# First batches of an attention and experts kernel: batch 0's keys made by VectorE and ScalarE, GpSimd's and ScalarE's later work put in another order

## The chip, the cores and the metric

The kernel runs on one core of one Trainium2 chip. The metric is the device time of one execution in microseconds, taken as the median of several runs. The engines are TensorE (PE: matmuls and transposes; PEld: its weight loads), VectorE (DVE), ScalarE (ACT), GpSimd (POOL) and SyncE (SP), which here only starts DMAs. Each engine works through its own list of instructions in order, and semaphores tie the lists together.

## The reference

The input x has 8 batches of 128 tokens with 256 features, the context 8 batches of 128 tokens with 64 features. Two residual steps are computed:

```python
x = x + xattn(layernorm(x), ctx, ctx)   # 32 query heads of 8, 8 key heads, keys and values are the context itself
x = x + ffn(layernorm(x))

# xattn: scores = einsum("bkgsd,bktd->bkgst", q, k) / sqrt(8); softmax over t; out = weights @ v
# ffn:   s = sigmoid(xf @ Wr.T + br)
#        the 4 best of 8 groups of experts (by the sum of their two best), then the 6 best experts, gates scaled to 2.5
#        sum over experts of gate * (relu(xf @ W1[e].T)**2 @ W2[e].T), 32 experts of width 128
#        + relu(xf @ Ws1.T)**2 @ Ws2.T   (the shared part, width 256)
```

Everything is in float32. To keep its precision in TensorE's faster type, the kernel splits operands into a rounded part ("hi") and a remainder ("lo") and multiplies both.

## The kernel before, in words

The work goes in this order: the first norm of all batches, attention batch by batch (8 batches), the second norm and the router, then 34 experts (2 of them are the shared part). The change touches what happens before and during attention of batches 0 to 3.

For a batch b the queries are normalized on VectorE (`queries`, L847) and put into `qsplit`, which holds four terms per head: rounded, remainder, rounded again, and a term for the shift of the softmax (the negated row maximum of the scores). TensorE turns `qsplit` by four transposes per half (`queries`, L334), ScalarE copies the result to `qT` (`copy_queries`, L595). The keys lie in `k_pad`: for each of four key heads a copy of the key terms that is zero but in that head's 32 rows. Scores (L347) are eight matmuls of 128x512 into two banks of PSUM. VectorE takes the maximum of each (`maxima`, L887). GpSimd rounds the maxima into the fourth term (`shifts`, L1171), TensorE turns the half again (`shifted_queries`, L361), ScalarE copies it (`copy_shifted`, L601), and TensorE computes the scores once more, transposed and with the shift inside (`shifted_scores`, L371); ScalarE takes the exponential (`weights_of`, L606), and eight matmuls multiply by the values (L382).

TensorE's list interleaves two batches: `attention` (L402) has for n in 0 to 7 a score of batch b, a shifted score of batch b - 1, and in fixed places the transposes of the other steps. For batch 0 the second half of the query is turned after score 2 and batch 1's first half after score 3. ScalarE's list (L622) has the exponentials of batch b - 1 with the copies between them.

The keys are made of three terms. ScalarE rounds them (`k_hi_of`, L712, first instruction) and scales them with `coef` (its second), GpSimd adds the third part (`key_parts`, L1230). For batches 0 and 1, GpSimd then multiplies with `own` into `k_pad` (`keys`, L1187). For later batches SP fills `k_pad` by DMAs (`fill_keys`, L257), which wait for `key_parts` and, for the tile of batch 2, for a clearing on GpSimd (L1255). `KEY_PARTS` makes five parts: batch 0, batch 1, batches 2 and 3, 4 and 5, 6 and 7.

Before attention, TensorE runs `WARM_UP` matmuls on zeros (L439). The first norm of batches 0 and 1 is computed by VectorE but for the power -0.5, which GpSimd does (L1195), followed by a Newton step on VectorE (L839); for batches 2 to 7 power and Newton step are GpSimd's (`power_and_newton`, L1200). ScalarE's list before batch 1 is: keys of batches 0 and 1, the two roundings of batch 1's query (L729), batch 0's two copies, the three later key parts, four weight roundings (`w1_hi_of`, `w2_hi_of`), the copy of batch 1's query, the copy of batch 0's shifted query. GpSimd's is: the power, keys of batch 0, the remainder of batch 1's query (L1251), keys of batch 1, power and Newton of the later batches, then the shifts of batch 0 with the clearing and the later key parts between.

Of the kernel before, what the change touches and what calls it, by code (L numbers as in the profile page):

```python
# [14 lines left out]
F32 = mybir.dt.float32  # L15
# [5 lines left out]
P = 128  # L21
B = 8
# [4 lines left out]
HD = 8  # L27
KV4 = 4
KVH = KV // KV4
WARM_UP = 32  # L30
KEY_TILES = 3
HEADS = KV * GROUP
TERMS = 4
# [28 lines left out]
def xattn_moe_kernel(nc, x_in, krep_in, v_in, w1_in, w2_in, wr_in, br_in, consts_in, fold_in, out):  # L62
    ctx = ExitStack()
    with ctx:
# [3 lines left out]
        def sem(name):  # L68
            return ctx.enter_context(nc.semaphore(name))
# [96 lines left out]
        cleared, zeros_ready = sem("cleared"), sem("zeros_ready")  # L166
        k_hi_ready, k_less_ready, k_terms_ready, k_pad_ready = (
            sem("k_hi_ready"), sem("k_less_ready"), sem("k_terms_ready"), sem("k_pad_ready"))
        k_pad_cleared = sem("k_pad_cleared")
        k_pad_filled = [[sem(f"k_pad_filled{n}_{half}") for half in range(KVH)] for n in range(KEY_TILES)]  # L170
        q_norm_ready, q_hi_ready, q_lo_ready, q_split_ready = (sem("q_norm_ready"), sem("q_hi_ready"), sem("q_lo_ready"),
                                                               sem("q_split_ready"))
# [160 lines left out]
        def _(pe):  # L333
# [13 lines left out]
            def scores(b, p, n):  # L347

                half, g = divmod(n, GROUP)
                tile = b % KEY_TILES  # L350
                if g == 0 and b < EARLY:
                    pe.wait_ge(k_pad_ready, KVH * b + half + 1)
                elif g == 0:
                    pe.wait_ge(k_pad_filled[tile][half], 16 * KV4 * ((b - EARLY) // KEY_TILES + 1))
                if g == 0:
                    pe.wait_ge(t1_copied, FILLS * b + half + 1)
                wait_reuse(pe, s_reduced, KV * b + n - 1)
                pe.matmul(ps[:, n % 2, :], qT[p][:, half, g, :], k_pad[tile][:, half, :, :].rearrange("p k t -> p (k t)"),  # L358
                          start=True, stop=True).then_inc(s_done, 1)
# [42 lines left out]
            def attention(b):  # L402

                p = b % 2
                for n in range(KV):
                    scores(b, p, n)
                    if b > 0:
                        shifted_scores(b - 1, 1 - p, n)
                    if n == (0 if b > 0 else 2):
                        queries(b, p, 1)  # L410
                    if b > 0 and n == 1:
                        shifted_queries(b - 1, 1 - p, 1)
                    if b > 1 and n == 2:
                        values(b - 2, 1)
                    if b < B - 1 and n == (7 if b in (1, 2) else 3):
                        queries(b + 1, 1 - p, 0)
                    if b > 1 and n == 4:
                        turn_values(b - 2)
                    if n == (5 if b > 0 else 6):
                        shifted_queries(b, p, 0)  # L420
                    if b > 0 and n == 6:
                        values(b - 1, 0)
                    if b == B - 1 and n in (3, 7):
                        pe.wait_ge(t1_copied, FILLS * B)
                        turn_tokens(n // 4)
# [165 lines left out]
        def _(act_eng):  # L591
# [14 lines left out]
            def weights_of(b, ns):  # L606

                for n in ns:
                    if n % KV4 == 0:
                        wait_reuse(eng, pv_done, KVH * b - 1 + n // KV4)  # L610
                    eng.wait_ge(st_done, KV * b + n + 1)
                    eng.activation(probs[:, n, :], ps[:, 2 + n % 2, :], ACT.Exp, scale=SOFTMAX_SCALE).then_inc(probs_ready, 1)  # L612

            def values_of(b):

                wait_reuse(eng, att_turned, b)
                eng.wait_ge(pv_done, KVH * (b + 1))
                eng.activation(attT[:, :], ps[:, 5, :], ACT.Copy).then_inc(attT_ready, 1)
# [7 lines left out]
            def attention(b):  # L626

                p = b % 2
                weights_of(b - 1, range(0, 1))
                copy_queries(b, p, 1)  # L630
                weights_of(b - 1, range(1, 2))
                copy_shifted(b - 1, 1 - p, 1)
                weights_of(b - 1, range(2, 3))
                if b > 1:
                    values_of(b - 2)
                weights_of(b - 1, range(3, 4))
                if 2 < b < B - 1:
                    copy_queries(b + 1, 1 - p, 0)
                if b == B - 1:
                    xT_hi_of(0)  # L640
                weights_of(b - 1, range(4, 5))
                if b == 2:
                    q_hi_of(1)
                weights_of(b - 1, range(5, 6))
                copy_shifted(b, p, 0)
                weights_of(b - 1, range(6, KV))
                if b in (1, 2):
                    copy_queries(b + 1, 1 - p, 0)
                    q_hi_of(0 if b == 1 else 2)
                if b == B - 1:  # L650
                    w1_hi_of(0, 0)
                    xT_hi_of(1)
# [59 lines left out]
            def k_hi_of(n):  # L712

                first, end = KEY_PARTS[n]
                eng.wait_ge(k_loaded[0 if first < EARLY else 1], 16)
                eng.activation(k_hi[:, first:end, :], krep[:, first:end, :], ACT.Copy).then_inc(k_hi_ready, 1)
                eng.wait_ge(consts_loaded, 16)
                eng.wait_ge(k_hi_ready, n + 1)
                eng.activation(k_parts[:, first:end, :], k_hi[:, first:end, :].bitcast(F32), ACT.Copy, scale=coef) \
                   .then_inc(k_less_ready, 1)  # L720

            eng.wait_ge(cleared, 1)
            eng.activation(warm[:, :], qsplit[0][:, 0, 3, 0:1], ACT.Exp)
            for n in range(EARLY):
                k_hi_of(n)
            eng.wait_ge(q_norm_ready, 2)
            eng.wait_ge(cleared, 2)
            for term in (0, 2):
# [1 line left out]
                               ACT.Copy).then_inc(q_second_hi_ready, 1)  # L730
            for f in range(FILLS):
                copy_queries(0, 0, f)
            for n in range(EARLY, len(KEY_PARTS)):
                k_hi_of(n)
            for j in (-2, -1):
                w1_hi_of(0, j)
                w2_hi_of(0, j)
            copy_queries(1, 1, 0)
            copy_shifted(0, 0, 0)
            for b in range(1, B):  # L740
# [85 lines left out]
        def _(dve):  # L826
# [47 lines left out]
                last = dve.bn_aggr(ln_mv[0][:, b, :], ln_stat[:, b, :])  # L874
            link(last)
            variance(0, slice(0, EARLY)).then_inc(var_ready, 1)
            newton(0, slice(0, EARLY), 1, ln1_ready)
            dve.wait_ge(ln1_ready, 1)
            queries(0)
# [277 lines left out]
        def _(pool):  # L1157
# [39 lines left out]
                pool.wait_ge(var_ready, count)  # L1197
                return pool.tensor_tensor(ln_rstd[n][:, bs], ln_var[:, bs], minus_half[:, bs], ALU.pow)  # L1198

            def power_and_newton(n, bs, count, steps, ready):  # L1200

                y, v, t = ln_rstd[n][:, bs], ln_var[:, bs], ln_t[:, bs]
                power(n, bs, count).then_inc(pool_step, 1)
                pool.wait_ge(pool_step, steps + 1)
                pool.tensor_tensor(t, y, y, ALU.mult).then_inc(pool_step, 1)
                pool.wait_ge(pool_step, steps + 2)
                pool.tensor_tensor(t, t, v, ALU.mult).then_inc(pool_step, 1)
                pool.wait_ge(pool_step, steps + 3)
                pool.tensor_scalar(t, t, -0.5, 1.5, ALU.mult, ALU.add).then_inc(pool_step, 1)
                pool.wait_ge(pool_step, steps + 4)  # L1210
                pool.tensor_tensor(y, y, t, ALU.mult).then_inc(ready, 1)

            pool.memset(minus_half[:, :], -0.5).then_inc(cleared, 1)
            pool.memset(gsum[:, :, ROUTE_GROUPS:], ABSENT)
            pool.memset(masked[:, :, EXPERTS:], ABSENT).then_inc(cleared, 1)
            pool.wait_ge(cleared, 4)
            power(0, slice(0, EARLY), 1).then_inc(power_ready, 1)
            def w1_lo_of(i, j):
# [11 lines left out]
            def key_parts(n):  # L1230

                first, end = KEY_PARTS[n]
                terms = k_parts if end <= EARLY else k_hi
                pool.wait_ge(k_less_ready, n + 1)
                pool.tensor_tensor(terms[:, first:end, :], k_parts[:, first:end, :], krep[:, first:end, :], ALU.add) \
                    .then_inc(k_terms_ready, 1)

# [5 lines left out]
                                   q_hi[:, first - DIRECT:end - DIRECT, :].bitcast(F32), ALU.subtract).then_inc(q_lo_ready, 1)  # L1243

            pool.wait_ge(consts_loaded, 16)
            for b in range(EARLY):
                key_parts(b)
                keys(b)
                if b == 0:
                    pool.wait_ge(q_second_hi_ready, 2)  # L1250
                    pool.tensor_tensor(qsplit[1][:, :, 1, :], xn[:, 1, :].rearrange("p (h d) -> p h d", d=HD),  # L1251
                                       qsplit[1][:, :, 0, :], ALU.subtract).then_inc(q_first_ready, 1)
            power_and_newton(0, slice(EARLY, B), 2, 0, ln1_ready)
            shifts(0, 0, 0)
            pool.memset(k_pad[EARLY][:, :, :, :].rearrange("p h k t -> p (h k t)").bitcast(F32), 0.0).then_inc(k_pad_cleared, 1)  # L1255
            key_parts(EARLY)
            shifts(0, 0, 1)
            key_parts(EARLY + 1)
# [5 lines left out]
            for b in range(2, B):  # L1264
# [7 lines left out]
                    queries(b + 1, 1 - p)  # L1272
                shifts(b, p, 0)
                if b == B - 2:
                    power_and_newton(1, slice(0, B // 2), 3, 4, ln2_ready)
                if b == 3:
                    w1_lo_of(0, -2)
                    w2_lo_of(0, -2)
# [86 lines left out]
```

## Time and profile before

| what | value |
|---|---|
| median of 3 runs | 304.22 us (304.19 to 305.14) |
| profiled execution | 304.02 us |
| its span | 302.2 us |
| PE busy | 282.7 us (94%) |
| ACT busy | 193.4 us (64%) |
| DVE busy | 179.5 us (59%) |
| POOL busy | 103.4 us (34%) |
| mean granted TensorE clock | 0.983 |

The busy shares are means over the whole span. The first 32 us, in which nothing runs as it does later, are read from the timeline of each engine. The granted clock is TensorE's: 1.00 is 2.4 GHz, 0.50 is 1.2 GHz.

### The profile page before, as it was taken

Reading aid. Unit: us, or ns where it says so; the run is one execution under the profiler, and the core shown is the slowest. Engines: PE = TensorE matmul, PEld = TensorE weight load, DVE = VectorE, ACT = ScalarE, POOL = GpSimd, SP = SyncE. Lnnn points to the kernel's source line nnn. Section 1 sums busy time; section 2 is a strip of 40 time slices with the busy share of each in tenths; the row PEclk is TensorE's granted clock in tenths of the full one; section 3 lists DMA queues with packets and bytes.
Section 4 is the critical chain, followed back from the end, with each engine's and each line's share of the span. In section 5 each row is a group of like instructions: output and inputs, shape, how many; then the busy total and the mean of one; then the engine's idle time right before and its main releaser. Section 6 shows DMA issues by size and latency. Waiting matters only on the chain.

```text
span 302.2 us, 4393 instructions
## 1 busy us (share of the span) xinstructions
PE 282.7 (94%) x1328; PEld 211.2 (70%) x1328; DVE 179.5 (59%) x312; ACT 193.4 (64%) x306; POOL 103.4 (34%) x167
## 2 busy tenths in 40 slices
PE   8869889999999577999999999999999999999994
PEld 6536545665546355878888888888888888888773
DVE  2967868777956866059355464463553553644764
ACT  4187878888884262677765766666657657666721
POOL 2682465435140113136332333233223323321350
PEclk9987999999999997999999999999999999999999
DMA  6700000002000001366554363353453443573003
GB/s 202 300 3 23 14 16 18 15 15 79 0 17 3 17 1 35 82 228 195 158 169 142 106 190 122 121 179 116 127 186 104 145 168 107 178 253 104 17 21 139
DMA packets 18574, 31.11 MB, mean 103 GB/s; under 512 B 2912, under 2 KB 13280, under 8 KB 18432
## 3 DMA queue, kind: packets, MB, share of 16 engines
q1 hardware_dynamic: 18416, 30.68, 31.8%
q10 hardware_dynamic: 144, 0.26, 0.2%
q8 instruction: 7, 0.11, 0.2%
q14 instruction: 7, 0.06, 0.1%
HBM read 28.96 MB, written 1.18 MB: 100 GB/s over the span
## 4 chain that ended last, share of the span: by engine, by line
PE 80%; DVE 7%; issue 3%; POOL 3%; DMA 3%; ACT 2%; DVEq 0%; SPq 0%; ACTq 0%; POOLq 0%
PE ps L514 30%; PE ps L482 27%; PE ps L358 6%; PE ps L377 5%; PE ps L390 5%; PE ps L368 2%; PE ps L344 2%; DMA x_all<-x_in 1%; DMA gate_bc<-gate_scratch 1%; PE ps L399 1%; DVE act L1122 1%; POOL act_lo L1299 1%; POOL ln_rstd L1198 1%; PE ps L454 1%; PE ps L463 1%
## 5 line engine op out<-in xcount | busy, mean ns | idle before, releaser
L1127 DVE TENSOR_TENSOR act_lo<-act,act_hi 128x1024 fp32r<-128x1024 f32 x31 | 38.3, 1234 | 67.1 <-ACT act_hi L710 67.1
L482 PE MATMUL ps<-xT_hi,w_hi 128*128 128x512 f32 x128 | 51.4, 402 | 3.4 <-POOL w_lo L1221 3.4
L1122 DVE TENSOR_TENSOR act<-probs,gate_bc 128x1024 f32<-128x1024 f32 x30 | 45.1, 1505 | 13.7 <-DMA gate_bc<-gate_scratch 10.5
L893 DVE TENSOR_REDUCE shift<-ps 128x4 f32<-128x512 f32 x64 | 43.3, 686 | 15.4 <-PE ps L358 14.3
L1227 POOL TENSOR_TENSOR w_lo<-w_raw,w_hi 128x256 fp32r<-128x256 f32 x34 | 29.5, 868 | 63.6 <-ACT w_hi L676 63.6
L514 PE MATMUL ps<-act_hi,w_hi 128*128 128x512 f32 x128 | 50.6, 396 | 0.5 <-POOL w_lo L1227 0.3
L482 PE MATMUL ps<-xT_hi,w_lo 128*128 128x512 f32 x128 | 51.1, 399 | 0.0
L482 PE MATMUL ps<-xT_lo,w_hi 128*128 128x512 f32 x128 | 51.0, 399 | 0.0
L514 PE MATMUL ps<-act_lo,w_hi 128*128 128x512 f32 x128 | 50.4, 394 | 0.0
L514 PE MATMUL ps<-act_hi,w_lo 128*128 128x512 f32 x128 | 50.1, 391 | 0.0
L1221 POOL TENSOR_TENSOR w_lo<-w_raw,w_hi 128x256 fp32r<-128x256 f32 x32 | 30.1, 942 | 57.8 <-ACT w_hi L668 57.8
L612 ACT ACTIVATE probs<-ps 128x512 f32<-128x512 f32 x64 | 37.9, 603 | 11.3 <-PE ps L377 11.3
L676 ACT ACTIVATE w_hi<-w_raw 128x256 fp32r<-128x256 f32 x34 | 14.1, 416 | 43.2 <-PE ps L514 43.0
L358 PE MATMUL ps<-k_pad,qT 128*128 128x512 f32 x64 | 31.3, 492 | 5.1 <-issue 3.3
L710 ACT ACTIVATE act_hi<-act 128x1024 fp32r<-128x1024 f32 x32 | 33.4, 1045 | 3.2 <-PE ps L514 2.2
L701 ACT ACTIVATE probs<-probs 128x1024 f32<-128x1024 f32 x32 | 33.4, 1045 | 0.0
L682 ACT ACTIVATE probs<-ps 128x1024 f32<-128x1024 f32 x30 | 30.4, 1013 | 3.6 <-PE ps L482 3.6
L482 PEld LDWEIGHTS ps<-xT_hi,w_hi 128*128 128x128 f32 x128 | 24.1, 189 | 10.4 <-POOL w_lo L1221 3.9
L514 PEld LDWEIGHTS ps<-act_hi,w_hi 128*128 128x128 f32 x128 | 24.3, 190 | 7.1 <-POOL w_lo L1227 1.0
L482 PEld LDWEIGHTS ps<-xT_hi,w_lo 128*128 128x128 f32 x128 | 24.3, 190 | 5.9
L482 PEld LDWEIGHTS ps<-xT_lo,w_hi 128*128 128x128 f32 x128 | 24.2, 189 | 5.5
L514 PEld LDWEIGHTS ps<-act_lo,w_hi 128*128 128x128 f32 x128 | 24.3, 190 | 5.3
(135 smaller groups left out, 372.9 us busy)
## 6 DMA issues: line engine op xcount, KB each, us to landing
gate_bc<-gate_scratch SPq DMA_DIRECT2D x30, 512.0 KB, 3.9
w_raw<-w_in SPq DMA_DIRECT2D x68, 128.0 KB, 2.1
v_all<-v_in SPq DMA_DIRECT2D x1, 1024.0 KB, 10.4
krep<-gate_scratch SPq DMA_DIRECT2D x2, 512.0 KB, 5.3
out<-x_all SPq DMA_DIRECT2D x4, 256.0 KB, 2.3
x_all<-x_in SPq DMA_DIRECT2D x1, 768.0 KB, 6.8
krep<-krep_in SPq DMA_DIRECT2D x1, 768.0 KB, 8.2
k_pad<-k_hi SPq DMA_DIRECT2D x48, 16.0 KB, 1.8
```

Of the source, the lines that this page charges most:

```text
L358: pe.matmul(ps[:, n % 2, :], qT[p][:, half, g, :], k_pad[tile][:, half, :, :].rearrange("p k t -> p (k t)"), start=True, stop=True).then_i ...
L482: last = pe.matmul(ps[:, bank, :], w[:, c, :], xt[:, c, toks], start=k == 0, stop=k == 3 * C - 1)
L514: last = pe.matmul(ps[:, 2 * c + h, :], w[:, c, :], a[:, toks], start=first and k == 0, stop=final and k == 2)
L612: eng.activation(probs[:, n, :], ps[:, 2 + n % 2, :], ACT.Exp, scale=SOFTMAX_SCALE).then_inc(probs_ready, 1)
L682: eng.activation(hid[:, (SHARED + j) % AHEAD, :], ps[:, 4 + 2 * p:6 + 2 * p, :].rearrange("p h t -> p (h t)"), ACT.Relu).then_inc(relu_don ...
L701: eng.activation(hid[:, slot, :], hid[:, slot, :], ACT.Square).then_inc(squared, 1)
L710: eng.activation(act_parts(i, j)[0], act[j % 2][:, :], ACT.Copy).then_inc(act_hi_ready, 1)
L893: dve.tensor_reduce(shift[:, n, :], ps[:, n % 2, :].rearrange("p (k t) -> p k t", k=KV4), AX_X, ALU.max, negate=True).then_inc(s_reduced, 1)
L1122: dve.tensor_tensor(act[j % 2][:, :], hid[:, slot, :], gates, ALU.mult).then_inc(act_done, 1)
L1127: dve.tensor_tensor(lo, act[j % 2][:, :], hi.bitcast(F32), ALU.subtract) \
L1221: pool.tensor_tensor(lo[:, :, :], w1_raw[j % 2][:, :, :], hi[:, :, :].bitcast(F32), ALU.subtract) \
L1227: pool.tensor_tensor(lo[:, :, :], w2_raw[j % 2][:, :, :], hi[:, :, :].bitcast(F32), ALU.subtract) \
```

## The change

- VectorE makes batch 0's key terms in one instruction (k_hi times coef plus krep), between the variance and the Newton step. ScalarE leaves out its scaled copy of batch 0 and multiplies batch 0's keys with `own` in eight activations (`first_keys`). GpSimd's two steps for batch 0 are gone.
- GpSimd waits for batch 0's split query before it makes batch 1's keys; the clearing of the third key tile moves to its start; the later batches' power, the first half of batch 0's shifts and the Newton steps follow in this order.
- ScalarE's later key parts and weight roundings move: batches 4 and 5 after the third exponential of attention(1), batches 6 and 7 after the sixth; two weight roundings each in attention(2) and attention(3), after the third and sixth exponential.
- TensorE: 24 warm-up matmuls instead of 32; batch 0's second half is turned after score 1, batch 1's first half after score 4.

```diff
-WARM_UP = 32
+WARM_UP = 24
# TensorE, scores
-                if g == 0 and b < EARLY:
-                    pe.wait_ge(k_pad_ready, KVH * b + half + 1)
+                if g == 0 and b == 0:
+                    pe.wait_ge(k_first_ready, half + 1)
+                elif g == 0 and b < EARLY:
+                    pe.wait_ge(k_pad_ready, half + 1)
# TensorE, attention
-                    if n == (0 if b > 0 else 2):
+                    if n == (0 if b > 0 else 1):
                         queries(b, p, 1)
-                    if b < B - 1 and n == (7 if b in (1, 2) else 3):
+                    if b < B - 1 and n == (4, 7, 7, 3, 3, 3, 3)[b]:
                         queries(b + 1, 1 - p, 0)
# ScalarE, attention(b)
                 weights_of(b - 1, range(2, 3))
                 if b > 1:
                     values_of(b - 2)
+                if b == 1:
+                    k_hi_of(EARLY + 1)
+                if b in (2, 3):
+                    w1_hi_of(0, b - 4)
                 weights_of(b - 1, range(3, 4))
...
                 weights_of(b - 1, range(5, 6))
+                if b == 1:
+                    k_hi_of(EARLY + 2)
+                if b in (2, 3):
+                    w2_hi_of(0, b - 4)
                 copy_shifted(b, p, 0)
# ScalarE, k_hi_of(n), behind the rounding
+                if n == 0:
+                    return
# ScalarE, start
+            def first_keys():
+                eng.wait_ge(k_terms_ready, 1)
+                for half in range(KVH):
+                    for k in range(KV4):
+                        last = eng.activation(k_pad[0][:, half, k, :], k_parts[:, 0, half * P:(half + 1) * P], ACT.Copy,
+                                              scale=own[:, k:k + 1])
+                    last.then_inc(k_first_ready, 1)
             for n in range(EARLY):
                 k_hi_of(n)
+            first_keys()
...
-            for n in range(EARLY, len(KEY_PARTS)):
-                k_hi_of(n)
-            for j in (-2, -1):
-                w1_hi_of(0, j)
-                w2_hi_of(0, j)
+            k_hi_of(EARLY)
             copy_queries(1, 1, 0)
             copy_shifted(0, 0, 0)
# VectorE, behind the first variance
+            dve.wait_ge(consts_loaded, 16)
+            dve.wait_ge(k_hi_ready, 1)
+            dve.scalar_tensor_tensor(out=k_parts[:, 0, :], in0=k_hi[:, 0, :].bitcast(F32), scalar=coef, in1=krep[:, 0, :],
+                                     op0=ALU.mult, op1=ALU.add).then_inc(k_terms_ready, 1)
             newton(0, slice(0, EARLY), 1, ln1_ready)
# GpSimd
             pool.memset(masked[:, :, EXPERTS:], ABSENT).then_inc(cleared, 1)
+            pool.memset(k_pad[EARLY][:, :, :, :].rearrange("p h k t -> p (h k t)").bitcast(F32), 0.0).then_inc(k_pad_cleared, 1)
...
-            for b in range(EARLY):
-                key_parts(b)
-                keys(b)
-                if b == 0:
-                    pool.wait_ge(q_second_hi_ready, 2)
-                    pool.tensor_tensor(qsplit[1][:, :, 1, :], ..., ALU.subtract).then_inc(q_first_ready, 1)
-            power_and_newton(0, slice(EARLY, B), 2, 0, ln1_ready)
+            pool.wait_ge(q_first_ready, 1)
+            key_parts(1)
+            keys(1)
+            pool.wait_ge(q_second_hi_ready, 2)
+            pool.tensor_tensor(qsplit[1][:, :, 1, :], ..., ALU.subtract).then_inc(q_first_ready, 1)
+            power(0, slice(EARLY, B), 2).then_inc(pool_step, 1)
             shifts(0, 0, 0)
-            pool.memset(k_pad[EARLY][:, :, :, :].rearrange("p h k t -> p (h k t)").bitcast(F32), 0.0).then_inc(k_pad_cleared, 1)
+            newton(0, slice(EARLY, B), 0, ln1_ready)
             key_parts(EARLY)
             shifts(0, 0, 1)
             key_parts(EARLY + 1)
             shifts(1, 1, 0)
             key_parts(EARLY + 2)
             shifts(1, 1, 1)
```

## Rows read from the trace of the kernel before

**Rows 1.** The page, part 2: TensorE's granted clock in 40 slices, in tenths.

```profile
PEclk9987999999999997999999999999999999999999
```

**Rows 2.** Timeline of TensorE, then the chain of waits: start us, us, what.

```profile
11.15 0.60 PE L344 MATMUL ps<-consts,qsplit 128*128 128x128 f32 x4
...
18.69 0.66 PE ps L368 x4
21.24 0.76 PE ps L358
31.72 0.47 PE ps L358
32.42 0.44 PE ps L344 x4
34.23 0.99 PE ps L390 x8
```

**Rows 3.** Timeline of VectorE: start us, us, engine, line, operation, out<-in, count, [idle before].

```profile
6.01 0.17 DVE L837 TENSOR_SCALAR ln_var<-ln_mv 128x2 f32<-128x2 f32 x1
7.08 0.69 DVE L843 TENSOR_TENSOR ln_t<-ln_rstd 128x2 f32<-128x2 f32 x1 [0.90 <-POOL ln_rstd L1198]
8.00 0.89 DVE L845 SCALAR_TENSOR_TENSOR ln_rstd<-ln_t,ln_rstd 128x2 f32<-128x2 f32 x1
8.93 1.10 DVE L848 TENSOR_SCALAR xn<-x_all,ln_mv,ln_rstd 128x256 f32<-128x256 f32 x1
10.47 0.42 DVE L865 TENSOR_TENSOR qsplit<-xn,qsplit 128x256 f32<-128x256 f32 x1
10.81 0.41 DVE L848 TENSOR_SCALAR xn<-x_all,ln_mv,ln_rstd 128x256 f32<-128x256 f32 x1
13.11 0.69 DVE L893 TENSOR_REDUCE shift<-ps 128x4 f32<-128x512 f32 x1
14.71 0.91 DVE L837 TENSOR_SCALAR ln_var<-ln_mv 128x6 f32<-128x6 f32 x1
```

**Rows 4.** Timeline of GpSimd.

```profile
6.33 0.71 POOL L1198 TENSOR_TENSOR ln_rstd<-ln_var,minus_half 128x2 f32<-128x2 f32 x1 [4.83 <-DVE ln_var L837]
7.83 2.05 POOL L1191 TENSOR_TENSOR k_pad<-k_parts,consts 128x512 fp32r<-128x512 f32 x2
12.05 0.73 POOL L1251 TENSOR_TENSOR qsplit<-xn,qsplit 128x256 f32<-128x256 f32 x1 [2.17 <-ACT qsplit L729]
15.70 1.34 POOL L1198 TENSOR_TENSOR ln_rstd<-ln_var,minus_half 128x6 f32<-128x6 f32 x1
18.40 0.23 POOL L1178 TENSOR_TENSOR qsplit<-shift,qsplit 128x16 f32<-128x16 f32 x1
19.48 1.27 POOL L1235 TENSOR_TENSOR k_hi<-k_parts,krep 128x512 fp32r<-128x512 f32 x1
```

**Rows 5.** Timeline of ScalarE.

```profile
5.63 0.51 ACT L719 ACTIVATE k_parts<-k_hi,consts 128x256 f32<-128x256 f32 x1
16.04 0.72 ACT L719 ACTIVATE k_parts<-k_hi,consts 128x512 f32<-128x512 f32 x1
19.34 0.40 ACT L668 ACTIVATE w_hi<-w_raw 128x256 fp32r<-128x256 f32 x1
20.57 0.57 ACT L599 ACTIVATE qT<-ps 128x512 fp32r<-128x512 f32 x1
```

**Rows 6.** Stretches: us, busy us of PE, PEld, DVE, ACT, POOL, then PEclk, DMA.

```profile
20.10:26.90 6.80, 5.66 (x17) 4.51 (x18) 3.31 (x8) 4.64 (x10) 2.27 (x4) 0.50 0.08 19
31.70:41.10 9.40, 8.64 (x52) 5.07 (x52) 7.10 (x14) 7.62 (x16) 4.59 (x13) 1.00 0.07 17
111.80:115.20 3.40, 0.00 (x0) 0.00 (x0) 3.23 (x8) 3.18 (x6) 3.13 (x3) 1.00 0.00 0
115.70:119.10 3.40, 3.40 (x10) 2.62 (x9) 2.67 (x9) 0.00 (x0) 0.15 (x1) 0.51 0.26 77
125.00:302.00 177.00, 172.82 (x754) 139.57 (x752) 91.71 (x70) 111.10 (x152) 54.33 (x59) 1.00 0.44 142
```

More of the change, by code:

```diff
@@ L168, in xattn_moe_kernel @@
             sem("k_hi_ready"), sem("k_less_ready"), sem("k_terms_ready"), sem("k_pad_ready"))
-        k_pad_cleared = sem("k_pad_cleared")
+        k_pad_cleared, k_first_ready = sem("k_pad_cleared"), sem("k_first_ready")
         k_pad_filled = [[sem(f"k_pad_filled{n}_{half}") for half in range(KVH)] for n in range(KEY_TILES)]
@@ L1198, in power, with newton @@
                 return pool.tensor_tensor(ln_rstd[n][:, bs], ln_var[:, bs], minus_half[:, bs], ALU.pow)
-            def power_and_newton(n, bs, count, steps, ready):
+            def newton(n, bs, steps, ready):
                 y, v, t = ln_rstd[n][:, bs], ln_var[:, bs], ln_t[:, bs]
-                power(n, bs, count).then_inc(pool_step, 1)
                 pool.wait_ge(pool_step, steps + 1)
@@ L1233, in key_parts @@
                 terms = k_parts if end <= EARLY else k_hi
-                pool.wait_ge(k_less_ready, n + 1)
+                pool.wait_ge(k_less_ready, n)
                 pool.tensor_tensor(terms[:, first:end, :], k_parts[:, first:end, :], krep[:, first:end, :], ALU.add) \
@@ L1245, in _ @@
             pool.wait_ge(consts_loaded, 16)
-            for b in range(EARLY):
-                key_parts(b)
-                keys(b)
-                if b == 0:
-                    pool.wait_ge(q_second_hi_ready, 2)
-                    pool.tensor_tensor(qsplit[1][:, :, 1, :], xn[:, 1, :].rearrange("p (h d) -> p h d", d=HD),
-                                       qsplit[1][:, :, 0, :], ALU.subtract).then_inc(q_first_ready, 1)
-            power_and_newton(0, slice(EARLY, B), 2, 0, ln1_ready)
+            pool.wait_ge(q_first_ready, 1)
+            key_parts(1)
+            keys(1)
+            pool.wait_ge(q_second_hi_ready, 2)
+            pool.tensor_tensor(qsplit[1][:, :, 1, :], xn[:, 1, :].rearrange("p (h d) -> p h d", d=HD),
+                               qsplit[1][:, :, 0, :], ALU.subtract).then_inc(q_first_ready, 1)
+            power(0, slice(EARLY, B), 2).then_inc(pool_step, 1)
             shifts(0, 0, 0)
-            pool.memset(k_pad[EARLY][:, :, :, :].rearrange("p h k t -> p (h k t)").bitcast(F32), 0.0).then_inc(k_pad_cleared, 1)
+            newton(0, slice(EARLY, B), 0, ln1_ready)
             key_parts(EARLY)
@@ L1274, in _ @@
                 if b == B - 2:
-                    power_and_newton(1, slice(0, B // 2), 3, 4, ln2_ready)
+                    power(1, slice(0, B // 2), 3).then_inc(pool_step, 1)
+                    newton(1, slice(0, B // 2), 4, ln2_ready)
                 if b == 3:
```

## The prediction

> **What bounds the kernel now.** The profiled execution took 304.02 us (span 302.2 us, 1.8 us around it); the median of the three runs is 304.22 us, 0.2 us above it, so a sum made against the profiled execution stands for the median within that. I read the page first: its clock row shows TensorE below full speed in slices 2 and 3 (15 to 30 us) and in slice 15 [rows 1]. Then the chain of waits. Past 31 us it is TensorE, batch after batch, so whatever moves the start of batch 2 moves the end. Before that the reader is to see it hop: the four transposes of batch 0's shifted queries at 18.69, then nothing on TensorE until batch 1's first score at 21.24; batch 2's first score comes at 31.72 [rows 2]. The question is when that score can start, and the timeline by engine answers it.
>
> VectorE [rows 3]: the first norm has two-element steps of 0.69 and 0.89 us where a like one takes 0.17, and a normalization of 1.10 where the next takes 0.41. Each of the long ones runs beside GpSimd's key work on batch 0; the pair of key products alone runs from 7.83 to 9.88 [rows 4]. The variance at 14.71 (0.91 us) has the second pair beside it. GpSimd's shifts of batch 0 are ready at 18.63, because they stand behind the power at 15.70 and its Newton steps [rows 4]; the transposes at 18.69 wait for them, and the eighth score is queued behind these. ScalarE [rows 5]: it rounds keys and then four weights until 20.57, and only then copies batch 1's queries; this copy releases the score at 21.24. Last, the clock, by stretches: from 20.1 to 26.9 TensorE runs at half, 1.2 GHz, so that batch 1 takes 31.72 - 21.24 = 10.48 us; after the empty stretch of 111.8 to 115.2 it falls again for 3.4 us [rows 6].
>
> **The change, part by part.**
>
> *First norm.* GpSimd's work on batch 0's keys goes, and batch 1's now waits for the first split query. The three VectorE steps fall to 0.17, 0.17 and 0.41: 0.52 + 0.72 + 0.69 = 1.93 us less [rows 3]. Added ahead of them is one two-input instruction of 128x256 (the key's third term). The two-input subtraction of that size at 10.47 takes 0.42; placed at 6.15 it ends at 6.57, inside VectorE's wait until 7.08 for the power. It could hold GpSimd's power, which starts at 6.33: by 0 (no row shows GpSimd held by VectorE) or by 0.24. I take the middle, 0.12. The Trainium skill (SBUF — State Buffer, Who interferes with whom) says that a VectorE instruction with two SBUF inputs and a GpSimd one that reads SBUF exclude each other, and that the one that issues first wins; rows 3 and 4 show VectorE as the loser alone. By that rule the whole 0.24 is paid, and the sum is 0.12 us higher. Batch 0's split query is then ready at 9.1 instead of 10.89, the second normalization at 9.4, and the statistics behind it leave VectorE free for the first maximum 1.8 us earlier, at 11.3 instead of 13.11.
>
> *Warm-up.* Eight matmuls fewer. In a dense stretch at full clock TensorE has one per 172.82/754 = 0.23 us [rows 6], so the first transposes can go at 11.15 - 1.85 = 9.3 [rows 2], just behind the split query, and end at 9.9.
>
> *Batch 0's keys on ScalarE.* The scaled copy of batch 0 goes (0.51), eight activations of 128x128 with a per-partition scale come, from 6.7 on. No row has this size. From 0.51 and 0.72 for 256 and 512 elements (0.82 ns each) [rows 5] one takes 0.41, or 3.3 us if none overlap; at the 0.31 from start to start of the weight roundings ((20.57 - 19.34)/4) it is 2.5. I take 2.9: done at 9.6. Behind them the two roundings of batch 1's query (0.72) at 9.65, the copy of the first transposes at 10.3, the first score at 10.9, the first maximum at 11.4. With 3.3 us the maximum comes 0.3 later; with 2.5 it stays, as VectorE is not there before 11.3. The Trainium skill (ScalarE: Activation LUTs, What ACT_TABLE_LOAD costs) prices an activation at 186 ns and 0.833 ns an element, 93 ns more with a pointer operand, 93 ns of overlap with the next. An estimate by that page is 2.4 us, and the sum would be 0.1 us lower at most.
>
> *Batch 0's maxima.* The variance has no key pair beside it any more (that ends at 12.2): 0.17 for 0.91. From 13.15 on, maxima of 0.66 follow each other: the seventh ends at 16.5, the eighth at 17.2. GpSimd: a key part (0.73, like the remainder at 12.05) and a key pair (2.05) from 9.3 on, the query remainder until 12.95, the power (1.34, after the variance) from 13.35 to 14.7, then the shifts at once, ready at 15.25 instead of 18.63, and Newton behind them until 16.3. The transposes of the shifted queries run at 15.4, ScalarE's copy of them ends at 16.65. The eighth score, behind these transposes, starts at 15.9, in time.
>
> *Start of batch 1.* Of ScalarE's work ahead of it one pair of key roundings stays (12.6 to 13.9); two pairs (1.33 each: two and a half take 16.04 to 19.34) and four weight roundings (0.31 each) move behind. The transposes of batch 1's query, one score later, run at 14.1, their copy ends at 15.4. So the first score of batch 1 waits for the seventh maximum: 16.6 instead of 21.24, 4.6 us earlier. What is late next is the shifted copy (16.65), level with it.
>
> *Batch 1 itself.* ScalarE now has 1.33 us of key rounding after its third exponential and again after its sixth. By my working the third ends at 20.0, the rounding at 21.3, the fourth at 21.8; TensorE's sixth shifted score waits for the fourth (21.85). On GpSimd the key part for batches 4 and 5 (1.27, as at 19.48) waits for that rounding and stands ahead of batch 1's shifts: 21.4 to 22.7, shifts ready at 23.25. TensorE's transposes for them come at 23.3, about 1 us after they could. Behind them two transpose groups (0.44 each), two pairs of scores (0.46) and eight value matmuls (0.99) [rows 2], latency and a copy: 3.5 us. Batch 2's first score starts at 26.85 instead of 31.72, 4.9 us earlier. Batch 1 thus takes 10.25 us at full clock, against 10.48 with the clock low for half of it: its own new waits take the place of the clock. SP's fills of batch 2's keys follow GpSimd's next key part, at 17.6 instead of 20.75. Before, they had 10.9 us until the score, now 9.2: at worst 1.7 us late, had they used it all; I take 0. GpSimd's clearing of that tile moves to 1.5 us, where GpSimd is idle until 6.33.
>
> *Batches 2 and 3.* Two weight roundings each, 0.31 apiece. ScalarE is busy 7.62 of 9.40 us in the first of these [rows 6], so 0.6 fits into its idle time; if a third of each shows, 0.2 for each batch: 0 to 0.4, I take 0.2. The remainders of these weights on GpSimd stay in batches 3 and 4, so nothing is queued there.
>
> *Sum without the clock:* -4.9 + 0.2 = -4.7, or 299.3 us.
>
> **The clock** is the largest unknown. Before, it fell after some 9 us in which TensorE was thinly used. The change ends the warm-up at 9.3, leaves three scores and four transposes for 10 to 13.2, and makes a near-idle stretch of its own from 20.5 to 23.3. I expect one fall in the first 30 us. In batch 0 it stretches the transposes (0.44 to 0.9) between the scores and costs 0.9; in batch 1 it doubles the 2.8 us of matmuls behind the stall until it is back, up to 1.7. Bounds for one fall 0.9 and 1.7, I take 1.3. **304.0 - 4.7 + 1.3 = 300.6 us.**
>
> **Rivals.**
> (A) The clock holds throughout: 299.3 us. For it: the thin stretch is about 7 us instead of 9. Against: it starts earlier, and there is a second one. 0.24.
> (B) My forecast, one fall: 300.6, from 300.2 to 301.0 by its price. 0.40.
> (C) Two falls, or one and waits in batch 1 (GpSimd's key part ahead of the shifts) about 1.5 us longer than worked out: 304.0 - 4.7 + 0.9 + 1.7 = 301.9, up to 303.0. 0.16.
> (D) With everything earlier, the empty stretch around 111.8 to 115.2 no longer brings the clock down: the 3.4 us of matmuls at half clock shrink by 1.7. From A 297.6, from B 298.9. Against: the stretch itself is unchanged. 0.11.
> (E) Slower: the clock falls at 13.3 and, as batch 1 keeps waiting for ScalarE and GpSimd, stays at 1.2 GHz through batch 1. TensorE is busy 8.64 of 9.40 us of a batch at full clock [rows 6], so at half a batch takes up to 17.3 us: 0.9 + (17.3 - 10.25) = 8.0 more, 307.3. It decides at the end of batch 1: if the clock is up by then, this is not so. Against it: before, the clock came back while batch 1 was still running. 0.06.
> (F) The change doesn't reach the end: the first batches are earlier, but a wait that does not move (a key fill, a weight) holds batch 2 or 3: 304.0. No such wait is in the chain past 31 us. 0.03.
>
> **How the numbers follow.** The likeliest case gives 300.6. The range 297.6 to 303.0 takes in A, B, C and nearly all of D; E and F lie outside. A change under 0.3% (0.9 us, about what a measurement of this kernel can tell from none) is F, with a little of C and E at their edges. Faster 0.88, same 0.06, slower 0.06.
>
> **What would show it.** Right: VectorE's steps after the first power 0.2 us or less and the normalization 0.41; the first maximum near 11.4; the shifts of batch 0 ahead of Newton, ready near 15.3; batch 1's first score near 16.6 and batch 2's near 26.9 (with a fall 28.2), TensorE waiting in batch 1 for GpSimd's shifts; one stretch at half clock before 30 us. Wrong: key activations that end after 10 us; a batch 1 over 11.5 us with the clock up; a batch 2 over 10 us; two stretches of half clock before 30 us.

## The result and the profile after

| | median | runs |
|---|---|---|
| before, run at the same time | 304.21 us | 304.12 to 305.14 (4 runs) |
| after | 302.21 us | 299.24, 302.00, 302.42, 304.16 |

By the medians the change gains 2.0 us, where 3.6 were forecast. The ratio over the runs is 0.9897, with a 95% interval of 0.9856 to 0.9938, which is 3.1 us and between 1.9 and 4.4; it leaves out the run of 304.16 us, which is in a slow state, and the median keeps it. So four runs show that the kernel is faster, but do not tell 2.0 us from 3.6. The four runs of the changed kernel have mean granted clocks of 0.994, 0.981, 0.981 and 0.972, in the order of their times. The profiled run is the one of 302.00 us (span 300.1 us); it shows most of the forecast's steps within half a microsecond, and then a longer loss to the clock.

VectorE in the changed kernel (start us, us, engine, line, operation, out<-in, count, [idle before]):

```profile
5.94 0.48 DVE L897 SCALAR_TENSOR_TENSOR k_parts<-k_hi,consts,krep 128x256 f32<-128x256 f32 x1
7.04 0.16 DVE L861 TENSOR_TENSOR ln_t<-ln_rstd 128x2 f32<-128x2 f32 x1 [0.61 <-POOL ln_rstd L1220]
7.43 0.16 DVE L863 SCALAR_TENSOR_TENSOR ln_rstd<-ln_t,ln_rstd 128x2 f32<-128x2 f32 x1
7.62 0.41 DVE L866 TENSOR_SCALAR xn<-x_all,ln_mv,ln_rstd 128x256 f32<-128x256 f32 x1
11.12 0.69 DVE L915 TENSOR_REDUCE shift<-ps 128x4 f32<-128x512 f32 x1
12.72 0.16 DVE L855 TENSOR_SCALAR ln_var<-ln_mv 128x6 f32<-128x6 f32 x1
```

The steps of [rows 3] that took 0.69, 0.89, 1.10 and 0.91 us now take 0.16, 0.16, 0.41 and 0.16. The added instruction ends at 6.42 and VectorE still waits 0.61 us for the power. The first maximum is at 11.12, forecast 11.4.

GpSimd and ScalarE in the changed kernel, against [rows 4, 5]:

```profile
6.17 0.83 POOL L1220 TENSOR_TENSOR ln_rstd<-ln_var,minus_half 128x2 f32<-128x2 f32 x1 [3.79 <-DVE ln_var L855]
14.55 0.23 POOL L1200 TENSOR_TENSOR qsplit<-shift,qsplit 128x16 f32<-128x16 f32 x1
20.99 1.27 POOL L1257 TENSOR_TENSOR k_hi<-k_parts,krep 128x512 fp32r<-128x512 f32 x1 [3.48 <-ACT k_parts L731]
...
6.46 2.45 ACT L741 ACTIVATE k_pad<-k_parts,consts 128x128 fp32r<-128x128 f32 x8
```

The power takes 0.83 us beside the added instruction, where it took 0.71: held by 0.12. (It takes 0.83 or 0.84 in all nine profiles that have the added instruction, and 0.71 in the five that do not.) The eight key activations take 2.45 us. Batch 0's shifts are ready at 14.78 (forecast 15.25, before 18.63). GpSimd's key part for batches 4 and 5 waits 3.48 us for ScalarE's rounding.

The chain of waits of the changed kernel (start us, us, what), where [rows 2] had 18.69 to 34.23:

```profile
16.25 0.47 PE ps L360
...
19.59 0.52 ACT k_hi L726
20.19 0.73 ACT k_parts L731
20.99 1.27 POOL k_hi L1257
22.99 1.12 PE ps L370 x4
24.10 0.43 PE ps L360
24.96 1.87 PE ps L392 x8
26.82 0.73 PE ps L360
27.55 0.43 PE ps L379
27.98 0.85 PE ps L344 x4
28.83 0.79 issue
29.62 0.47 PE ps L360
```

Batch 1's first score starts at 16.25 instead of 21.24. Inside batch 1 the chain leaves TensorE for ScalarE's key rounding and GpSimd's key part, and TensorE's transposes come at 22.99 (forecast 23.3). From there everything on TensorE takes twice its time: the eight value matmuls 1.87 us instead of 0.99, and batch 2's first score starts at 29.62, 2.1 us earlier than before.

Stretches of the changed kernel (us, busy us of PE, PEld, DVE, ACT, POOL, then PEclk and DMA), against [rows 6]:

```profile
18.00:20.00 2.00, 1.82 (x10) 1.10 (x7) 1.83 (x5) 2.00 (x5) 0.00 (x0) 1.00 0.10 25
20.00:22.00 2.00, 1.17 (x3) 0.37 (x2) 2.00 (x5) 1.81 (x5) 1.01 (x1) 1.00 0.10 25
22.20:22.40 0.20, 0.00 (x0) 0.00 (x0) 0.20 (x1) 0.20 (x1) 0.20 (x2) 0.96 0.11 28
22.40:22.60 0.20, 0.00 (x0) 0.00 (x0) 0.15 (x1) 0.20 (x2) 0.20 (x1) 0.50 0.00 0
28.80:29.00 0.20, 0.03 (x1) 0.00 (x0) 0.00 (x0) 0.07 (x1) 0.07 (x1) 0.50 0.00 0
28.00:30.00 2.00, 1.21 (x6) 0.81 (x5) 0.28 (x1) 1.50 (x3) 0.54 (x3) 0.70 0.06 15
29.60:39.00 9.40, 8.65 (x52) 5.15 (x52) 7.10 (x14) 8.08 (x18) 4.35 (x11) 1.00 0.06 16
```

The clock goes to 1.2 GHz at 22.4, in the stall, and stays there for 6.8 us, to the end of batch 1: a mean of 0.70 from 28 to 30 is half clock until 29.2 and full clock from there. Batch 2 then takes 9.4 us as before.

### The profile page after: what moved, and what is told of

Same layout as the page of the kernel before. It is cut to its first block, busy times and chain, and to the rows that moved or that the text cites. A ratio compares the mean times of both kernels' runs of the same rounds, so it can differ in the third digit from the quotient of the medians.

```text
span 300.1 us, 4382 instructions
## 1 busy us (share of the span) xinstructions
PE 280.8 (94%) x1320; PEld 208.8 (70%) x1320; DVE 177.1 (59%) x313; ACT 195.0 (65%) x313; POOL 100.0 (33%) x164
## 4 chain that ended last, share of the span: by engine, by line
PE 80%; DVE 7%; ACT 4%; DMA 3%; POOL 3%; issue 3%; DVEq 0%; SPq 0%; ACTq 0%; POOLq 0%
PE ps L516 30%; PE ps L484 27%; PE ps L392 6%; PE ps L360 5%; PE ps L379 5%; PE ps L370 2%; PE ps L344 2%; DMA gate_bc<-gate_scratch 1%; DMA x_all<-x_in 1%; DVE shift L915 1%; PE ps L401 1%; DVE act L1144 1%; POOL act_lo L1321 1%; ACT probs L614 1%; PE ps L456 1%
## 5 line engine op out<-in xcount | busy, mean ns | idle before, releaser
L1249 POOL TENSOR_TENSOR w_lo<-w_raw,w_hi 128x256 fp32r<-128x256 f32 x34 | 29.3, 862 | 63.7 <-ACT w_hi L686 63.7
L1243 POOL TENSOR_TENSOR w_lo<-w_raw,w_hi 128x256 fp32r<-128x256 f32 x32 | 29.1, 911 | 58.8 <-ACT w_hi L678 58.8
L516 PEld LDWEIGHTS ps<-act_hi,w_lo 128*128 128x128 f32 x128 | 24.5, 191 | 5.5
```

Source lines behind the costliest of these rows:

```text
L516: last = pe.matmul(ps[:, 2 * c + h, :], w[:, c, :], a[:, toks], start=first and k == 0, stop=final and k == 2)
L1243: pool.tensor_tensor(lo[:, :, :], w1_raw[j % 2][:, :, :], hi[:, :, :].bitcast(F32), ALU.subtract) \
L1249: pool.tensor_tensor(lo[:, :, :], w2_raw[j % 2][:, :, :], hi[:, :, :].bitcast(F32), ALU.subtract) \
```

## The experiments

The first question was whether the clock's fall in batch 1 took back what the forecast had counted on, and whether it follows from the stall there. Times are medians. A ratio is worked out over the runs, against runs of the kernel before made at the same time, and need not be the quotient of the medians. Some kernels that are set side by side were run at different times; the kernel before then had medians of 304.21, 304.32, 304.51 and 304.37 us, so such differences carry some 0.3 us.

**More matmuls where TensorE waits (a_fill, b_fill).** In each of the two kernels, matmuls on zeros into a bank that nothing uses yet (15 in the changed kernel, whose edit is shown, 18 in the kernel before):

```diff
+                    if b == 0:
+                        fillers((3, 0, 0, 2, 1, 1, 0, 1)[n])
                     scores(b, p, n)
+                    if b == 1 and n == 5:
+                        fillers(3)
...
+                    if b == 1 and n == 5:
+                        fillers(4)
                     if n == (5 if b > 0 else 6):
                         shifted_queries(b, p, 0)
```

> The changed kernel with 15 more matmuls on zeros where TensorE waits: 8 between batch 0's scores, 3 and 4 ahead of batch 1's sixth shifted score and of its shifted queries. Theory (the clock's fall in batch 1 follows from TensorE's near-idle 20.7 to 23.0 us and took back about 2.8 us): no stretch at half clock before 30 us in any run, batch 2's first score at 26.5 to 27.0 instead of 29.62, 299.3 us within 0.4, and the runs close together. Rival (the waits themselves, not the clock, hold batch 2): the extra matmuls gain nothing, 302 us or, where they stand in the way, up to 1 us more.

Measured: 301.52 us (299.68 to 302.55), ratio 0.9906 [0.9876, 0.9936].

> The kernel before with 18 more matmuls on zeros where TensorE waits in batch 0 and ahead of batch 1's first score. Theory (the clock's fall cost the kernel before little, as ScalarE held batch 1 anyway): no half clock before 30 us, batch 2's first score at 30.7 to 31.2 instead of 31.72, 303.4 us. Rival (the fall costs the same in both kernels, 2.8 us): 301.4 us.

Measured: 303.41 us (302.00 to 305.00), ratio 0.9956 [0.9928, 0.9984].

Neither profile has half clock before 30 us, and batch 2's first score is at 27.74 and 30.01 us. But the changed kernel's time did not follow (299.3 us were expected): its 1.9 us at batch 2 are 0.4 at 113 us. The chain shows where they went (a_fill):

```profile
95.40 0.71 POOL q_hi L1253
96.24 2.90 PE ps L494 x6
99.14 0.70 PE ps L446 x4
```

Six matmuls take 2.90 us where six in the same chain take 1.58 at full clock: the clock fell again, in a wait of the router stage where the two kernels without extra matmuls show none in their profiles. The kernel before with its waits filled lost its lead in the same place: 1.7 us earlier at batch 2, the same six matmuls at 2.90 us, and 304.06 us in the profiled run against 304.02. Its median is the 303.4 us that was expected, but not for the reason given, that the early fall costs it little. So what comes after attention has falls of its own that come and go.

**The same, with the router stage filled too (a_late, a_allfill, b_late, b_allfill).** The late kernels have 8, 5 and 12 matmuls on zeros ahead of three waits between 95 and 113 us; the other two have them there and in attention (9 there in the changed kernel, 16 in the kernel before):

```diff
             pe.wait_ge(att_ready, B)
+            fillers(8, 3)
             layer1(0, 1, 0)
             turn_tokens(3)
+            fillers(5, 3)
             router(1)
...
+            fillers(12, 3)
             layer1(0, 2, 0)
```

> The changed kernel with matmuls on zeros only in the waits of the router stage (8, 5 and 12 of them, around 95 to 113 us), none in attention. The extra matmuls of the first try showed a fall there that comes and goes. Theory (the late falls cost 1.7 us each and differ from run to run; the early one is the change's own): no half clock after 90 us, the early fall at 22 to 29 us in most runs, two groups of times, 297.5 us where the clock holds early and 300.3 where it falls; median 300. Rival (the early fall costs little, and the scatter is all late): all runs near 298.5.

> The changed kernel with matmuls on zeros both in the router stage and in attention (3 in batch 0, 3 and 3 in batch 1's waits). Theory: full clock throughout, 297.7 us, runs within 0.5 us of each other, 2 to 3 us under the same kernel without the early ones. Rival (early fall cheap): within 0.7 us of it.

> The kernel before with the same matmuls on zeros in the router stage alone. Theory: late falls gone, the early one at 20 us stays, 302.4 us. Rival (late falls cost nothing, as GpSimd and DMAs end last there): 304.2 us.

> The kernel before with matmuls on zeros in the router stage and in batch 0. Theory: full clock throughout, batch 2's first score at 30.0, 300.6 us, 1.7 us under the kernel without the early ones; against the changed kernel at full clock (297.7) the change itself is then worth 2.9 us, and the clock takes 1 us of it back. Rival (the forecast's sum without the clock, 4.7 us, holds between two kernels at full clock): 302.4 us.

| | router stage filled | attention too | the early fall |
|---|---|---|---|
| before (304.51 with nothing filled) | 302.51 (301.64 to 303.02) | 300.77 (300.43 to 301.26) | 1.74 us |
| changed | 299.69 (299.35 to 301.52) | 298.12 (297.62 to 298.29) | 1.57 us |
| difference | 2.82 us | 2.65 us | |

The ratios to the kernel before are 0.9883 [0.9853, 0.9912] and 0.9795 [0.9766, 0.9824] for the two kernels at full clock. This table settles the size: at full clock the change is worth 2.65 us; the early fall costs both kernels about the same; the falls of the router stage cost 2.0 us before, and about 2.5 (302.21 - 299.69) after, the latter from a median of four scattered runs. For the pair at full clock 2.9 us were expected; the two groups at 297.5 and 300.3 that were expected for a_late did not come: four of its runs lie between, at 299.35 to 299.83, and two above, all with a clock of 0.983 to 0.993. The profiled run of a_late has one of the longer falls (6.8 us; 300.85 us, batch 2's first score at 30.09). At full clock, in a_allfill, batch 1 reads as the forecast drew it:

```profile
21.61 0.50 PE L379 MATMUL ps<-qT,k_pad 128*128 128x512 f32 x1
21.95 0.86 PE L406 MATMUL ps<-zeros 128*128 128x512 f32 x3
23.16 0.66 PE L370 MATMUL ps<-consts,qsplit 128*128 128x128 f32 x4 [0.35 <-POOL qsplit L1213]
24.22 1.07 PE L392 MATMUL ps<-probs,v_all 128*32 128x512 f32 x8
27.18 0.47 PE L360 MATMUL ps<-k_pad,qT 128*128 128x512 f32 x1 [0.79 <-issue]
```

The transposes at 23.16 to batch 2's first score at 27.18 are 4.0 us; in the changed kernel they were 29.62 - 22.99 = 6.6.

**ScalarE's order alone (a_actorder, bo_late).** Once taken out of the changed kernel (all roundings ahead of batch 1's query again), once put alone into the kernel before, there with the router stage filled:

```diff
# a_actorder
-            k_hi_of(EARLY)
+            for n in range(EARLY, len(KEY_PARTS)):
+                k_hi_of(n)
+            for j in (-2, -1):
+                w1_hi_of(0, j)
+                w2_hi_of(0, j)
             copy_queries(1, 1, 0)
...
-                if b == 1:
-                    k_hi_of(EARLY + 1)
-                if b in (2, 3):
-                    w1_hi_of(0, b - 4)
...
```

> The changed kernel with ScalarE's later work put back where it was: all key roundings and the four weight roundings ahead of the copy of batch 1's query. Forecast's theory (moving them is most of the earlier start of batch 1, but they come back as waits inside batch 1): batch 1's first score at 18.1 instead of 16.25, batch 1 without the stall, batch 2's first score 27.5 if the clock holds, so 300.1 us, and up to 302.5 with a fall: within 1 us of the changed kernel. Rival (ScalarE's order is the change's gain as a whole): 303.5 us or more.

Measured: 302.30 us (300.73 to 303.24), ratio 0.9926 [0.9901, 0.9950], against 302.21 with the order. Its profile falls elsewhere than the changed kernel's: 3.4 us in batch 1, with batch 2's first score at 28.72 instead of 29.62, and again in the router stage, where the six matmuls take 2.80 us (97.17).

> The kernel before with ScalarE's later order of the changed kernel and nothing else of it, and matmuls on zeros in the router stage alone, against 302.51 us without this order. Theory (the order alone moves batch 1's start from 21.46 to 19.6, where the shifted copy holds it, and pays with the stall inside batch 1): 301.5 to 302.5 us. Rival (ScalarE's queue is what held the start, as the forecast weighed it): 300 us.

Measured: 303.03 us (301.19 to 304.17) against 302.51 without the order; 301.5 to 302.5 were expected.

In neither place does the order show a gain, in runs whose falls differ; alone at full clock it was not run. In bo_late batch 1 starts 2 us earlier than in b_late and meets the same waits: TensorE's sixth shifted score waits 0.67 us for ScalarE, its transposes 1.04 us for GpSimd's shifts, and batch 2 starts at 32.22 (30.98 in b_late), with the clock down from 26.7 to 30.1. This points to the rest of the change as the source of the 2.65 us: the first norm, the keys of batch 0, GpSimd's order, the transposes and the shorter warm-up. Of these only the warm-up was taken out alone (below).

**The rounding out of batch 1 (a_split, s_allfill, sw_allfill).** The rounding for batches 4 and 5 fits into two idle times of ScalarE ahead of batch 1; a_split has nothing else, s_allfill has the matmuls on zeros in batch 0 and the router stage, and sw_allfill besides has GpSimd's key part behind the shifts:

```diff
             k_hi_of(EARLY)
+            k_round(EARLY + 1)
             copy_queries(1, 1, 0)
+            k_scale(EARLY + 1)
             copy_shifted(0, 0, 0)
...
-                if b == 1:
-                    k_hi_of(EARLY + 1)
...
# sw_allfill, GpSimd
-            key_parts(EARLY + 1)
             shifts(1, 1, 0)
+            key_parts(EARLY + 1)
             key_parts(EARLY + 2)
```

> The changed kernel, but the key rounding for batches 4 and 5 is not after batch 1's third exponential: its two instructions go into ScalarE's idle time ahead of batch 1 (one ahead of the copy of batch 1's query, one behind it). Theory (ScalarE's rounding and GpSimd's key part behind it stall TensorE in batch 1): the stall of 20.7 to 23.0 is gone, batch 1 takes 9.0 to 9.5 us at full clock, batch 2's first score at 25.5 to 26.0 where the clock holds; 298.2 us without a fall, 300 with one. Rival (the thin batch 0, with its shorter warm-up, brings the clock down): the fall stays, earlier (14 to 20 us), and the time stays within 1 us of 302.

Measured: 299.10 us (298.52 to 300.41), ratio 0.9841 [0.9805, 0.9877]; batch 2's first score at 26.35, no half clock before 30 us in the profile.

> The changed kernel with the key rounding for batches 4 and 5 in ScalarE's idle time ahead of batch 1, and matmuls on zeros in the router stage and three in batch 0. Theory (stall and clock are both costs of their own): full clock throughout, 297.0 us, runs within 0.5 us, 1.1 us under the changed kernel at full clock (298.12). Rival (with the clock up, the stall in batch 1 costs nothing): 298.1 us.

Measured: 296.74 us (296.57 to 297.05), ratio 0.9759 [0.9732, 0.9786].

> As the kernel with the rounding moved and matmuls on zeros, and GpSimd's key part for batches 4 and 5 behind batch 1's first shifts instead of ahead of them. With the rounding moved alone, VectorE's normalization at 18.09 took 1.46 us beside this key part. Theory (they exclude each other): 0.41 again, batch 1's first shifts 1 us earlier, 296.2 us; VectorE's later casts in batch 1 may meet the key part instead. Rival (batch 1 is held by TensorE's own order): no change, 297.0 us.

Measured: 295.99 us (295.58 to 296.32), ratio 0.9730 [0.9703, 0.9757]. It is faster than both kernels.

So the stall in batch 1 costs 1.4 us at full clock (298.12 - 296.74), where the forecast had put 1 us on GpSimd's part of it. The last 0.75 us (296.74 - 295.99) goes with the wait between VectorE and GpSimd. a_split first (in s_allfill the same normalization takes 1.47), then sw_allfill:

```profile
18.09 1.46 DVE L874 TENSOR_SCALAR xn<-x_all,ln_mv,ln_rstd 128x256 f32<-128x256 f32 x1
18.11 1.29 POOL L1265 TENSOR_TENSOR k_hi<-k_parts,krep 128x512 fp32r<-128x512 f32 x1
```

```profile
17.65 0.41 DVE L883 TENSOR_SCALAR xn<-x_all,ln_mv,ln_rstd 128x256 f32<-128x256 f32 x1
20.88 1.40 POOL L1274 TENSOR_TENSOR k_hi<-k_parts,krep 128x512 fp32r<-128x512 f32 x1
21.65 0.91 DVE L900 TENSOR_TENSOR qsplit<-xn,qsplit 128x256 f32<-128x256 f32 x1
23.08 1.50 DVE L883 TENSOR_SCALAR xn<-x_all,ln_mv,ln_rstd 128x256 f32<-128x256 f32 x1
```

The normalization that waited for the key part is back at 0.41. The later VectorE steps now wait instead (0.91 and 1.50 us), without holding batch 2: from batch 1's first score to batch 2's it takes 8.67 us, and 9.45 in s_allfill.

**The warm-up (w_late).** The changed kernel with the router stage filled and the 32 warm-up matmuls of before:

```diff
-WARM_UP = 24
+WARM_UP = 32
```

> The changed kernel with 32 warm-up matmuls instead of 24 and matmuls on zeros in the router stage alone, against 299.69 us with 24. Theory (the fall comes from batch 1's stall): the first transposes at 10.85 instead of 9.05, the first maximum 1.2 us later, the early fall still there: 300.7 us. Rival (the shorter warm-up brings the fall): no early fall, 298.8 us or less.

Measured: 299.98 us (299.50 to 303.17) against 299.69 with 24. The delay came as expected (first maximum at 12.62 instead of 11.12), but the early fall is not in the profile, and five of the six runs have clocks of 0.997 to 1.000, where with 24 matmuls all six had 0.983 to 0.993. The stall is still there (stretches of w_late):

```profile
20.00:22.00 2.00, 1.83 (x7) 0.91 (x5) 1.89 (x5) 1.91 (x5) 0.00 (x0) 1.00 0.10 25
22.00:24.00 2.00, 0.67 (x2) 0.19 (x1) 2.00 (x4) 1.90 (x5) 1.50 (x2) 1.00 0.10 25
24.00:26.00 2.00, 1.52 (x11) 0.85 (x14) 0.64 (x2) 1.91 (x5) 0.85 (x3) 1.00 0.10 25
```

So the theory that the fall follows from batch 1's stall alone does not hold: the same stall, 0.67 us of work in two, passed at full clock. The rival holds in part. The shorter warm-up goes with the fall, but it also starts batch 0 earlier, and the two cancel. Timeline of w_late:

```profile
8.69 0.42 DVE L890 TENSOR_TENSOR qsplit<-xn,qsplit 128x256 f32<-128x256 f32 x1
10.74 0.60 PE L344 MATMUL ps<-consts,qsplit 128*128 128x128 f32 x4
17.75 0.47 PE L360 MATMUL ps<-k_pad,qT 128*128 128x512 f32 x1 [0.20 <-DVE shift L922]
28.50 0.47 PE L360 MATMUL ps<-k_pad,qT 128*128 128x512 f32 x1 [0.79 <-issue]
```

The split query is ready at 9.11, and its transposes stand behind the longer warm-up until 10.74; batch 2's first score comes at 28.50, and at 27.18 in a_allfill. The five runs with the clock up have a median of 299.57 us against 298.12: at full clock about 1.4 of the 2.65 us hang on taking eight matmuls out of the warm-up; left in, they hold back most of what the first norm gains. How the warm-up and the stall combine stays open; what is shown is that the clock stays up before 30 us in each profile with the waits filled, with the stall taken away, or with the longer warm-up.

## Why the prediction was right or wrong

*First norm.* Right. The three steps fell by 1.95 us (forecast 1.93). The 0.12 us taken for GpSimd's power is what the power lost. The rule of the Trainium skill (SBUF — State Buffer, Who interferes with whom) on two SBUF inputs named the right pair, now with GpSimd as the loser; of the 0.24 worked out from it the trace shows half. In a_split a normalization, which reads one tensor and two scalars, took 1.05 us longer beside GpSimd's key part.

*Keys on ScalarE.* Right in direction: 2.45 us where 2.9 was taken and 2.5 was the low end. The estimate by the Trainium skill (ScalarE: Activation LUTs, What ACT_TABLE_LOAD costs), 2.4 us, was closer than the middle of the rows.

*Start of batch 1.* Right: 16.25 for 16.6, released by VectorE's maximum as forecast. One reading of before was off: TensorE did not stand still from the transposes at 18.69 to 21.24, the eighth score ran from 19.10 for 0.47 us.

*Waits in batch 1.* Right in place and order: the sixth shifted score at 21.45 (21.85), the shifts ready at 22.94 (23.25), the transposes at 22.99 (23.3). What follows the transposes was mis-sized: 3.5 us were taken to batch 2's first score, and at full clock it is 4.0 (23.16 to 27.18 in a_allfill). The chain of before showed 3.8 for the same steps with the clock up, from this line to the score at 31.72:

```profile
27.93 0.44 PE ps L368 x4
```

So batch 1 takes 10.77 us in a_allfill and 10.75 in w_late, which has no extra matmuls there, where 10.25 were forecast.

*The clock.* This is the step that failed. One fall in the first 30 us was expected, and one is in the profile, but its price was mis-sized. Taken was 1.3 us, bounded at 0.9 and 1.7. In the profiled run the way from batch 1's transposes to batch 2's first score took 6.63 us instead of 4.02: 2.6 us. The bound of 1.7 let the clock come back while the matmuls behind the stall still ran; it stayed down for 6.8 us, as long as in the stretch of [rows 6], and doubled nearly all of them. A fall of 3.4 us, as in bo_late, made the same way 5.6 us long. In the median the early fall costs 1.57 us (a_late against a_allfill), which is inside the bounds. That is luck in part: of the price, 0.9 us stood for transposes in batch 0, where the clock stayed at 1.00. The median of 302.21 lies above the forecast's 300.2 to 301.0 and in the range of rival C (301.9 to 303.0), but neither of C's conditions is in the profile: there is one early fall, and the shifts were ready 0.3 us before their time. The run of 299.24 us, with a clock of 0.994, lies near rival A's 299.3; it was not profiled, so whether its clock held is not shown.

*The scatter.* The three runs of before that stood ahead of the forecast lay within 1 us; later 25 runs of the same kernel reached from 302.94 to 306.38 us, with clocks of 0.989 to 0.969. The late falls that rival D treated as one fixed stretch cost about 2 us or more in both kernels and differ from run to run. The median of 302.21 is one of four runs with that scatter.

*What the change is worth.* The forecast's 4.7 us without the clock set a kernel at full clock against one that had fallen. At the same clock it is 2.65 us, and with the 1.74 us of before's early fall it comes to 4.4. From 304.2 that leaves 299.8; the changed kernel's own early fall (1.57) and the half us by which the late falls cost it more than before give about 301.9, near the 302.21 measured. The forecast took the late falls as unchanged. ScalarE's queue did hold batch 1's start, as forecast, but releasing it gains nothing alone: a_actorder and bo_late show no gain, as what is moved behind becomes waits in batch 1.

## What to carry to other kernels

Work moved out of a start-up phase has to go into idle time of its engine, not just later: behind the third exponential it stalled two other engines, in ScalarE's idle time ahead of batch 1 the same two instructions made no stall (296.74 for 298.12 us at full clock). A step that gets faster has to be looked at with all that it releases: the first norm's gain would have waited behind the warm-up. Where a profile shows TensorE's clock falling, compare two versions with the waits filled as well: the four kernels with filled waits separated a change of 2.65 us from falls worth 1.6 to about 2.5 us. And VectorE steps on SBUF beside long two-input GpSimd work are worth a look for each pair: putting one key part behind the next shifts gained 0.75 us.

## What the runs showed of the hardware

The clock fell at 22.4 us although TensorE's longest wait after the warm-up was until then below 1 us (0.94 us ahead of 10.61, 0.78 ahead of 21.45, and it was half a us into the next one): no long pause stood ahead of it. In w_late the same stall passed without a fall. It fell in a_fill in a 2.5 us wait of the router stage that passed at full clock in the profiles of both kernels. Once down it stayed for 6.8 us in batch 1 of both kernels' profiles, and for 3.4 us in their router stages, in that of a_fill and in batch 1 of bo_late. Matmuls on zeros count as use: with 34 of them the profile of the changed kernel has the clock at 1.00 throughout, and they cost less than they gain (298.12 for 302.21 us).
